# Projection of batch 0: single tiles of x, transposes of the identity on TensorE, product order in the first Q groups, V scale by bits, slab steps in the heads

## The edit

x of batch 0 and the weights come in other pieces and another order; five buffers (two of them w13) take the raw weights where three did. TensorE transposes the identity 38 times ahead of the first tiles and 6 times behind them, into a bank that is not read. The first two groups of Q are computed together, product by product, and the low parts of Wq are only waited for by the third product. The splits of Wk come after group 1, the normalisation of the second half after group 2, its transposes after groups 4, 5 and 6. Newton's step for the root takes one instruction less. The scale of V is inverted by an exclusive or on its exponent bits, in the instruction that masks them, and follows group 8. Slab 2 makes two stages ahead of the heads instead of three and eight steps in heads 0 and 1 instead of four; slab 3 is loaded after slab 2 is stored.

```diff
@@ -62,12 +62,18 @@
 WO_AT = [0, 1, 12, 13]
+WV_ABS_AFTER = {5: (0, 1), 6: (2, 3)}
+BOUND_AFTER = 8
 WV_AT = {9: (0, 1), 10: (2, 3)}
 MAX_BEFORE = {1: [0], 2: [1, 2], 3: [3, 4], 4: [5, 6], 5: [7]}
 MT_BEFORE = 7
 NB = 4
 GROUPS = 4
 GMM = 3 * KT
+X_PARTS = [(0, 1), (1, 2), (2, 3), (3, 4), (4, 6), (6, 8)]
+XT_AFTER = {4: (4,), 5: (5,), 6: (6, 7)}
+SPLIT_WK_AFTER, ROOT_AFTER = 1, 2
+BUSY_FIRST, BUSY_LAST = 38, 6
 NORM_AT = [(1, 0), (1, 1)]
...
@@ -339,33 +349,35 @@
             def load_weight(b, i):
-                if i >= 3:
-                    sp.wait_ge(split_lo, split_no(b, i) - 2)
-                k = stage_no(b, i)
-                sp.dma_start(stage[k % 3][:], (wq, wk)[i // KT][i % KT * P:(i % KT + 1) * P, :]
-                             ).then_inc(stage_in[k % 3], 16)
+                if i >= 5:
+                    sp.wait_ge(split_lo, split_no(b, i) - 4)
+                sp.dma_start(raw[i % 5], (wq, wk)[i // KT][i % KT * P:(i % KT + 1) * P, :]
+                             ).then_inc(weight_in[i % 5], 16)
             def load_first(b):
                 xv = x[b].rearrange("(t p) d -> p t d", p=P)
-                def load_pair(i):
-                    sp.dma_start(xb[:, 2 * i:2 * i + 2, :], xv[:, 2 * i:2 * i + 2, :]
-                                 ).then_inc(x_loaded[i], 16)
-
-                load_pair(0)
-                load_pair(1)
-                for i in range(3):
+                def load_part(i):
+                    at = slice(*X_PARTS[i])
+                    sp.dma_start(xb[:, at, :], xv[:, at, :]).then_inc(x_loaded[i], 16)
+
+                for i in range(TPC):
+                    load_part(i)
+                if b == 0:
+                    sp.wait_ge(x_loaded[0], 16)
+                for i in range(KT):
                     load_weight(b, i)
-                load_pair(2)
-                load_pair(3)
+                load_part(TPC)
+                load_part(TPC + 1)
+                load_weight(b, KT)
             def load_slab(s):
                 if s >= 2:
                     sp.wait_ge(wht_stored, (s - 1) * 16)
                 sp.dma_start(wht_in[s % 2][:], w2[:, :, s * P:(s + 1) * P].rearrange("a p d -> p a d")
-                             ).then_inc(wht_loaded, 16)
+                             ).then_inc(wht_loaded[s % 2], 16)
...
@@ -435,6 +447,7 @@
                         store_slab(2)
+                        load_slab(3)
                     if b == 0 and j == 10:
...
@@ -533,9 +548,11 @@
                 if st == 0:
-                    pool.wait_ge(wht_loaded, (s + 1) * 16)
+                    pool.wait_ge(wht_loaded[s % 2], (s // 2 + 1) * 16)
                     if s == D // P - 1:
                         pool.wait_ge(wht_stored, s * 16)
+                if s == 2 and st == 2:
+                    pool.wait_ge(wht_stored, s * 16)
                 if s > 0 or st > 0:
...
@@ -585,24 +602,20 @@
                         mask(n * NS + s)
-                    if n == 1:
-                        slab_step(2, 3, 1, 1)
                     if j > 0:
                         combine(n - 1, 1)
                     if j + 1 < NH:
                         for piece in range(4):
                             pool.wait_ge(exp_done, n * NS + 4 + piece)
                             w13_low(n + 1, piece)
-                    if n == 0:
-                        slab_step(2, 3, 0, 0)
+                            if n < 2 and piece % 2:
+                                slab_step(2, 2 + n, 0, piece // 2)
                     mask(n * NS + 2 * TPC)
                     combine(n, 0)
-                    if n == 0:
-                        slab_step(2, 3, 0, 1)
                     for s in range(2 * TPC + 1, NS):
                         mask(n * NS + s)
-                        if n == 0 and s == NS - 1:
-                            slab_step(2, 3, 1, 0)
+                        if n < 2 and s >= NS - 2:
+                            slab_step(2, 2 + n, 1, s - NS + 2)
                         if b == 0 and 2 <= j < 10 and s >= NS - 2:
...
@@ -619,7 +632,7 @@
                 if b == 0:
-                    transform_slab(2, 3)
+                    transform_slab(2, 2)
                 heads(b)
...
@@ -658,17 +670,20 @@
                     root(b, 0)
+                    for i in range(KT - 1):
+                        split_weight(b, i)
                     for t in range(TPC):
                         xt(b, t)
-                        split_weight(b, t)
-                    root(b, 1)
-                for i in range(KT, 2 * KT):
-                    split_weight(b, i)
-                for t in range(TPC, NT):
-                    xt(b, t)
-                    qk(t - TPC)
-                for g in range(TPC, NQK):
+                    split_weight(b, KT - 1)
+                for g in range(NQK):
                     qk(g)
+                    if g == SPLIT_WK_AFTER:
+                        for i in range(KT, 2 * KT):
+                            split_weight(b, i)
+                    if b == 0 and g == ROOT_AFTER:
+                        root(b, 1)
+                    for t in XT_AFTER.get(g, ()):
+                        xt(b, t)
                     if g - 1 in WV_AT:
...
@@ -858,21 +872,19 @@
                     dve.wait_ge(bound_ps, KT)
-                    dve.tensor_scalar(v_scale[:], M[:, 0, :], 1e-30, 1.0 / V_TOP, ALU.max, ALU.mult
+                    dve.tensor_scalar(v_scale[:], M[:, 0, :], 1e-30, 2.0 / V_TOP, ALU.max, ALU.mult
                                       ).then_inc(v_scale_step, 1)
                 elif step == 1:
                     dve.wait_ge(v_scale_step, 1)
-                    dve.tensor_scalar(bits, bits, 0x7F800000, None, ALU.bitwise_and).then_inc(v_scale_step, 1)
-                elif step == 2:
-                    dve.wait_ge(v_scale_step, 2)
-                    dve.reciprocal(v_scale[:], v_scale[:]).then_inc(v_scale_step, 1)
+                    dve.tensor_scalar(bits, bits, 0x7F800000, 0x7F800000, ALU.bitwise_and, ALU.bitwise_xor
+                                      ).then_inc(v_scale_step, 1)
                 else:
                     dve.wait_ge(unscale_ps, 1)
                     dve.reciprocal(v_unscale[:], M[:, 1, :].rearrange("p (k c) -> p k c", k=KT)[:, :, 0]
                                    ).then_inc(unscale_done, 1)
             def scale_wv(b, kt):
-                dve.wait_ge(v_scale_step, 3)
+                dve.wait_ge(v_scale_step, 2)
                 dve.wait_ge(wv_in, (b + 1) * 16)
...
@@ -900,15 +913,13 @@
                 dve.reciprocal(tmp[:, c], std[:, c]).then_inc(newton, 1)
-                dve.wait_ge(newton, 5 * n + 1)
-                dve.tensor_tensor(tmp[:, c], tmp[:, c], var[:, c], ALU.mult).then_inc(newton, 1)
-                dve.wait_ge(newton, 5 * n + 2)
-                dve.tensor_tensor(tmp[:, c], tmp[:, c], std[:, c], ALU.add).then_inc(newton, 1)
-                dve.wait_ge(newton, 5 * n + 3)
-                dve.tensor_scalar(tmp[:, c], tmp[:, c], 0.5, None, ALU.mult).then_inc(newton, 1)
-                dve.wait_ge(newton, 5 * n + 4)
+                dve.wait_ge(newton, 4 * n + 1)
+                dve.scalar_tensor_tensor(tmp[:, c], tmp[:, c], 0.5, var[:, c], ALU.mult, ALU.mult).then_inc(newton, 1)
+                dve.wait_ge(newton, 4 * n + 2)
+                dve.scalar_tensor_tensor(tmp[:, c], std[:, c], 0.5, tmp[:, c], ALU.mult, ALU.add).then_inc(newton, 1)
+                dve.wait_ge(newton, 4 * n + 3)
                 dve.reciprocal(rstd[:, c], tmp[:, c]).then_inc(newton, 1)
-                dve.wait_ge(newton, 5 * n + 5)
+                dve.wait_ge(newton, 4 * n + 4)
                 for t in tiles:
...
@@ -931,27 +942,27 @@
                         xt(b, t)
-                        split_weight(b, t)
+                    for i in range(KT):
+                        split_weight(b, i)
                     statistics(b, 1)
-                    normalise(b, 1)
-                for i in range(KT, 2 * KT):
-                    split_weight(b, i)
-                for t in range(TPC, NT):
-                    xt(b, t)
-                    qk(t - TPC)
-                for g in range(TPC, NQK):
+                for g in range(NQK):
                     qk(g)
+                    if g == SPLIT_WK_AFTER:
+                        for i in range(KT, 2 * KT):
+                            split_weight(b, i)
+                    if b == 0 and g == ROOT_AFTER:
+                        normalise(b, 1)
+                    for t in XT_AFTER.get(g, ()):
+                        xt(b, t)
                     if b == 0:
-                        if g < KT + KT // 2:
-                            wv_absolute(2 * (g - KT))
-                            wv_absolute(2 * (g - KT) + 1)
-                        if g == 2 * KT:
+                        if g in WV_ABS_AFTER:
+                            for kt in WV_ABS_AFTER[g]:
+                                wv_absolute(kt)
+                        if g == BOUND_AFTER:
```

(88 more changed lines are left out.)

## What the kernel has to compute

```python
def reference(x, Wq, Wk, Wv, Wo, W1, W2, W3):   # x: (2, 1024, 512)
    xn = layernorm(x)
    q, k, v = (heads(xn @ W.T) for W in (Wq, Wk, Wv))      # 16 heads of 32
    s = softmax(causal(q @ k.T / sqrt(32))) @ v            # then back to 512
    s = s @ Wo.T
    h = fwht(silu(xn @ W1.T) * (xn @ W3.T))                # 2048 wide
    return x + s * silu(h @ W2.T)
```

## Where the time went without the edit

| What | us |
| --- | --- |
| Time before, median of 3 (lowest, highest) | 991.86 (991.58, 993.2) |
| Time of the profiled execution | 991.9 |
| Its span | 990.2 |
| TensorE busy (share of the span) | 962.1 (97%) |
| VectorE busy | 711.7 (72%) |
| GpSimd busy | 365.1 (37%) |
| TensorE busy in the stretch 0 to 20 us | 6.52 |
| TensorE busy, 20 to 30, 30 to 40 and 40 to 60 us | 9.71, 10.00, 20.00 |
| TensorE busy, 60 to 80 and 80 to 100 us | 18.32, 20.00 |
| GpSimd busy, 60 to 80 and 80 to 100 us | 17.07, 12.87 |
| Reciprocal of the V scale on VectorE (128x512), from 51.41 us | 3.35 |
| A split of 128x512 on VectorE, high part on ScalarE | 0.68, 0.60 |
| Granted TensorE clock, 15 to 20 us, and in the stretches of 5 to 20 us after it up to 100 us | 0.66, 1.00 |

### Its profile

One profiled execution on the slowest core, in us unless ns is written; L12 is line 12 of the kernel. 1 busy time (PEld: TensorE's weight loads), 2 busy tenths in 40 slices (PEclk: granted clock), 3 DMA queues, 4 the chain that ended last, 5 costly groups with the idle time before them and its releaser, 6 DMA issues. The chain is left out here.

```text
span 990.2 us, 18471 instructions
## 1 busy us (share of the span) xinstructions
PE 962.1 (97%) x6344; PEld 790.0 (80%) x6344; DVE 711.7 (72%) x1438; ACT 559.2 (56%) x1180; POOL 365.1 (37%) x587
## 2 busy tenths in 40 slices
PE   4999999999999999999999999999999999999997
PEld 3878788888888887787788878888888888788886
DVE  7686889898898877746554578888888888743343
ACT  3322776766767768723343247776776776843221
POOL 1996665664654542000001014354454453410000
PEclk9999999999999999999999999999999999999999
DMA  7777243233234213961136712323223222172111
GB/s 248 255 225 220 55 119 87 54 85 78 55 97 108 63 36 108 361 222 53 55 117 234 212 34 75 87 55 92 72 73 86 58 76 55 45 304 79 43 43 42
DMA packets 57996, 110.57 MB, mean 112 GB/s; under 512 B 5552, under 2 KB 22576, under 8 KB 57392
## 3 DMA queue, kind: packets, MB, share of 16 engines
q1 hardware_dynamic: 57904, 109.40, 36.1%
HBM read 75.56 MB, written 33.55 MB: 110 GB/s over the span
## 5 line engine op out<-in xcount | busy, mean ns | idle before, releaser
L994 DVE TENSOR_TENSOR p_lo<-stage,p_hi 128x512 f16<-128x512 f32 (+2 forms) x288 | 193.6, 673 | 68.7 <-ACT p_hi L703 66.9
L693 ACT ACTIVATE stage<-s 128x512 f32<-128x512 f32 (+2 forms) x288 | 152.0, 528 | 100.9 <-PE s L1236 100.9
L1275 PE MATMUL f<-xt_hi,w_hi 128*128 128x512 f32 x512 | 202.1, 395 | 0.0
L1275 PE MATMUL f<-xt_hi,w_lo 128*128 128x512 f32 x512 | 201.9, 394 | 0.0
L1275 PE MATMUL f<-xt_lo,w_hi 128*128 128x512 f32 x512 | 201.5, 394 | 0.0
L703 ACT ACTIVATE p_hi<-stage 128x512 f16<-128x512 f32 (+2 forms) x288 | 159.8, 555 | 13.7 <-POOL stage L561 10.6
L561 POOL TENSOR_SCALAR_AFFINE_SELECT stage<-stage 128x128 f32<-128x128 f32 x192 | 69.0, 367 | 226.6 <-ACT stage L693 226.6
L1236 PE MATMUL s<-qk_st 98*128 98x512 f32 (+2 forms) x384 | 144.7, 378 | 3.6 <-ACT stage L693 2.2
L982 DVE CUSTOM_DVE_ANT_0 m<-m,causal 128x1024 f32<-128x1024 f32 (+3 forms) x128 | 131.5, 1027 | 11.0 <-PE m L1220 11.0
L568 POOL TENSOR_TENSOR w_lo<-w,w_hi 128x256 fp32r<-128x256 f32 x128 | 119.0, 960 | 28.5 <-ACT w_hi L721 27.3
L1275 PEld LDWEIGHTS f<-xt_hi,w_lo 128*128 128x128 f32 x512 | 96.8, 189 | 16.8
(11 more groups left out here) (155 smaller groups left out, 1836.8 us busy)
## 6 DMA issues: line engine op xcount, KB each, us to landing
qk_st<-qk_parts SPq DMA_DIRECT2D x96, 256.0 KB, 4.2
w<-w1w SPq DMA_DIRECT2D x32, 512.0 KB, 3.5
qk_parts<-qk_hi SPq DMA_DIRECT2D x32, 256.0 KB, 2.2
qk_parts<-qk_lo SPq DMA_DIRECT2D x32, 256.0 KB, 2.7
xb<-x SPq DMA_DIRECT2D x8, 512.0 KB, 5.6
wht_in<-w SPq DMA_DIRECT2D x4, 1024.0 KB, 7.9
w_butterflied<-wht_in SPq DMA_DIRECT2D x4, 1024.0 KB, 5.8
stage<-w_butterflied SPq DMA_DIRECT2D x16, 256.0 KB, 4.1
```

What stands on the lines that cost most here:

```text
L693: act.activation(expd[q % NE][:, 0:end - need], SB[q % 2][:, 0, need - start:end - start], ACT.Exp).then_inc(exp_done, 1)
L994: dve.tensor_tensor(p_lo[q % NP][:, 0:end - need], expd[q % NE][:, 0:end - need], p_hi[q % NP][:, 0:end - need], ALU.subtract).then_inc(p_ ...
L1275: mm = pe.matmul(F[m][:, 0, :], w, v, start=k == 0, stop=k == GMM - 1)
```

## Expected

TensorE was taken to bound the kernel from about 20 us on. Gains of 5.5 + 1.7 + 1.7 = 8.9 us, less 1 us for late masks, gave 983.9 us, range 981.5 to 988.0.

## Timing with the edit

The kernel needs nearly the same time, 0.31% less.

The changed kernel takes 988.63 us (median of 7, 986.42 to 989.77), the kernel before 991.86 us beside it: a ratio of 0.9969, with an interval of 0.9958 to 0.9979. It is 3.2 us faster, where 983.9 us and a gain of 8.0 us were forecast; the range began at 981.5 and ended at 988.0 us. The profiled execution took 988.81 us.

A forecast was written before the change was run, and what follows sets the result against it.

The forecast's parts named there:

- earlier first product: Start of group 0: smaller x tiles and no wait for low parts start it near 11.5 us, not 17.0: 5.5 us.
- the clock: Groups 0 to 3, 17.00 to 31.66 us: identity transposes raise TensorE's slow clock, saving about 1.7 us.
- vanished wait before V: Before V's groups: without its 3.35 us reciprocal the scale chain fits under groups 10 to 15, saving 1.7 us.
- late masks: Heads: GpSimd begins its slabs some 3 us later and the heads come 9 us earlier: 1 us taken off.
- case for the other side: Slow-clock transposes, stalls in groups 4 to 8 and late first masks eat the gain: 993 us; slower had chance 0.02.

## Looking back

### Why the prediction was wrong

The forecast was 983.9 us and a gain of 8.0 us: 5.5 us from an earlier first product, 1.7 us from the clock, 1.7 us from a vanished wait before V, and 1 us off for late masks. The gain was 3.2 us. The step that failed is the last: what the slab part costs in heads 0 to 2 was 4.8 us of lead, not 1 us.

**The main cause: a 1 MB load ahead of a transfer that TensorE needs.** The change loads slab 3 of W2 in head 1, behind slab 2's store and ahead of Q and K of head 4. TensorE then waits 1.7 us for these and works at a granted clock of 0.67 and 0.50 until 146 us. With that one load moved behind Q and K of head 4 the kernel took 985.23 us instead of 988.63, and the stretch from head 2 to head 3 took 18.98 us instead of 22.52: 3.5 us. The last piece of Q and K landed at 139.2 us instead of 142.2, and the changed kernel's TensorE had wanted it at 140.5. The store in front has a part in it too. It waits 3.6 us for GpSimd's last step of slab 2 and holds up what is behind it: Q and K of head 4 were issued 4.0 us after head 2's first scores, 2.2 us after them with the load moved, and 1.1 us ahead of them in the old kernel and with the whole slab part undone. The prediction did not have this step at all. It read the slab part as work of GpSimd alone and asked only whether the masks would be late; it never followed what the moved load stands in front of in the queue. The Trainium skill (DMA: Bandwidth & Descriptors, "Queues, rings and completion order") says that transfers issued by one engine lie in one row of rings and each DMA engine takes its descriptors in ring order; by that rule a load in front delays what is behind it, and the two orders of this case agree (142.2 and 139.2 us).

**GpSimd's steps in the heads cost 1.3 us more.** The 1 us for late masks had the right engine and about the right size for this part, but partly for another reason. The prediction feared that GpSimd would come late to the heads. It did begin its slabs 5.4 us later than before, and not 3, but the first mask still followed 2.5 us of idle time. The loss came inside the heads: with the load already moved, heads 0 to 2 still took 56.12 us against 54.78 before, and with the slab part undone the stretch from head 1 to head 3 was 36.5 us instead of 37.8 (36.4 before). One mask of head 1 stood 1.6 us behind GpSimd's other work, a slab step the last of it, and kept ScalarE idle for 1.39 us; and VectorE's subtractions of 128x512 took 0.87 us on the mean beside the steps and 0.75 us without them. Which of the two weighs more is open. Undone altogether, the slab part left the kernel at 986.39 us; put alone into the old kernel it made it slower, 994.01 us against 991.91.

**The first product: right, a little over-sized.** Expected 11.5 us in place of 17.0; it started at 12.1, for 4.9 us. The normalised tiles came as forecast (8.68 us against 8.7).

**The clock: the size was right, the reason only in part.** From group 0 to group 2 the lead grew by another 1.6 us, where 1.7 us were forecast; 0.48 us is taken out here for each of the two sets of tile transposes that moved away (a group with its set took 3.2 us, one without 2.72 us). But without the 44 transposes of the identity the kernel took 986.68 us against 985.23 with them, in ranges that overlap; the first scores of its heads came 0.5 us later, and its products ran at full rate from the start. The old kernel's pause of 3.7 us between its transposes and group 0 is only 0.7 us there, and this is the likelier reason; it was not tried by itself.

**The wait for V: gone as forecast, but new waits came that were priced at nothing.** The 1.7 us did go; the chain without the reciprocal fits. But between group 2 and group 9 1.5 us of lead were lost, in two new waits that the prediction had only in its case for the other side. Group 4, the first of K, began 1.34 us after the product before it instead of 0.23, as Wk's last slices land behind 1 MB of Wv: 1.1 us, of which the trace prints 0.95 as idle time. Group 8 began 0.62 us after the product before it: 0.4 us. There the trace has VectorE ending the last low parts of x at 37.5 us, held up by the absolute values of Wv (3.27 us for two), and TensorE going on at 37.6 us. Another 0.4 us went at the wait for Q and K of head 0. With Wv's load put behind Wk the first of these waits vanished. The sum before the heads is so 4.9 + 1.6 - 1.5 + 1.7 - 0.4 = 6.3 us, as measured at the first score.

**The rest.** 6.3 less 4.8 us in heads 0 to 2 leaves 1.5 us; the lead grows again to 3.1 us by the end. The old kernel had short waits of its own later, 0.9 us at 223 us for one, which the new one does not meet. Nothing in the change aims at this, and the prediction had no term for it: by what is known, these 1.6 us of the gain are luck. Why these small waits come and go was not tried.

### What to carry to other kernels

When a transfer is moved, list what stands behind it in the same queue and when each of these is wanted, and also what the transfer itself waits for, as those behind it wait too. Here 1 MB in front made the last of three transfers of 256 KB land 3 us later, and a lead gained upstream makes the wanted times earlier and so the margin smaller. A pause of TensorE is priced with the slow clock that may follow it, which doubled it here. And where DMA is busy for nearly all of the first 20 us (a share of 0.94 in the changed kernel), the order of the loads should be the order in which TensorE wants them: here Wv came before the Wk that is used first. Putting it behind took TensorE's wait away, but the gain was too small to show in the time (984.94 against 985.23 us).

### What the runs showed of the hardware

Transposes of the identity, one after the other, had a pitch (start to start) of 0.21 us up to the 16th and 0.11 us from the 17th on, 6.2 us into the execution. In the run with only slab 3's load moved the change came at the 24th, in the one with Wv's load moved as well at the 21st. Two stretches of the changed kernel (us, PE busy and transposes begun or under way, PEld, granted clock, DMA share, GB/s):

```profile
2.70:4.70 2.00, 1.98 (x10) 1.99 (x11) 1.00 0.98 308
...
6.70:8.70 2.00, 2.00 (x19) 1.79 (x17) 1.00 0.99 311
```

The pitch halves, as between the levels of 1.2 and 2.4 GHz, and TensorE had done nothing but fp32 transposes until then. The granted clock is printed as 1.00 all the while, so at the very start it is the pitch that tells the level. In the run without transposes of the identity the 16 transposes of the tiles all had the pitch of 0.21 us, and the products behind them came at full rate. The Trainium skill (TensorE: Matmul & The Clock Gate, "Part 4: PE-mode transpose") says of a transpose on TensorE that the full clock does not engage for it; in these runs it did, and the measurement decides.

The clock also fell after a short rest: TensorE had been idle from 140.5 to 142.2 us and then had 0.67 and 0.50 of its clock to 146 us, for about 1.8 us on top of the pause (3.5 us in all, less the wait of 1.7 us). With a pause of 0.7 us at the same place, when the old kernel had the slab part alone, it kept 1.00.

VectorE's subtraction of two SBUF tensors of 128x512 took 0.68 us while GpSimd was idle and 1.44 us (2.88 for two) while it worked, in the changed kernel at 19 and 53 us:

```profile
19.25 0.68 DVE L861 TENSOR_TENSOR w_lo<-w,w_hi 128x512 fp32r<-128x512 f32 x1
...
52.98 2.88 DVE L893 TENSOR_TENSOR w_lo<-wv_raw,w_hi 128x512 fp32r<-128x512 f32 x2
```

The lengthened subtractions of the heads, 0.87 us against 0.75 us on the mean, fit this: with four more steps of GpSimd in heads 0 and 1, results of VectorE come late although GpSimd is idle for a third of heads 0 to 2.
